# A state-space group loop re-cut into nine slots on every engine, with the decayed tokens made by VectorE

### What is the reference?

```python
proj = einsum('bsd,od->bso', rmsnorm(x) * norm_w, in_proj_w)   # 512 tokens, 8192 gate, 8192 hid, B, C, dt
hBC  = silu(causal_conv(hBC, conv_w, conv_b))                   # 4 taps along time
hid, B, C = split(hBC)                                          # 128 heads of 64, 8 groups of 16 heads
dt   = softplus(dt + dt_bias);  A_full = -exp(A_log) * dt
hc   = hid * dt                                                 # in chunks of 128 tokens, 2 for each of 2 sequences
L    = exp(segsum(A_full))                                      # within a chunk
Y_diag = (C B^T * L) hc
decay_states = exp(A_cs[..., -1:] - A_cs)                       # a chunk's tokens, decayed to its end
Y_off  = C (sum of B decay_states hc) exp(A_cs)                 # into the second chunk
y    = (Y_diag + Y_off + D * hid) * silu(gate)
y    = y * rsqrt(mean(y*y over the group) + eps) * gnorm_w
out  = x + y @ out_proj_w
```

### What does the change do?

All engine streams of the group loop are written as slots, nine to a group. In slot s TensorE projects pair s (slot 0: B and C; slot s: hid and gate of tile s-1), then runs the output matmuls of tile s-4, the transposes of tile s-1 and the y matmuls of tile s-2; a group's last tiles run in the next group's slots 0 to 2. `hcd` is now one VectorE product from `tr_ps` with `dtd_tok` = decay * dt, right behind `hc`; it was two GpSimd products from `hc`. The exponentials come in two batches of four tiles a group (slots 0 and 4), before in four of two. The off-diagonal B C products move to the second half of `tr_ps`, and the sums of squares, their mean and the four additions to `x_acc` to slot 2 of the next group. GpSimd still subtracts the even rows of `m_mat` and VectorE the odd ones.

```diff
+ABS_AT = {5: (0,), 6: (1,), 7: (2,), 8: (3, 4), 1: (5,), 2: (6,), 3: (7,)}
+ODD_AT = {4: (0,), 5: (1,), 6: (2,), 7: (3, 4), 0: (5,), 1: (6,), 2: (7,)}
+EXP_AT = {0: (0, 1, 2, 3), 4: (4, 5, 6, 7)}
+class Slot:
...
+    def tile(self, k):
+        u = self.s - k
+        if u >= 0:
+            return (self.g, u) if self.new and u < U else None
+        u += SLOTS
+        return (self.before, u) if self.before is not None and u < U else None
...
         @block.gpsimd
...
+            def slot(at, last=False):
+                if at.tile(3):
+                    gated_y(*at.tile(3))
+                if at.tile(2):
+                    off_matrix(*at.tile(2))
+                if at.tile(3):
+                    low_y(*at.tile(3))
+                    add_sq(*at.tile(3))
+                if at.new:
+                    for u in ODD_AT.get(at.s, ()):
...
+                            even_dif(at.g, u)
...
-                def decay(u):
-                    pool.wait_ge(hc_done, U * g + u + 1)
-                    for hh in range(2):
-                        ins = nc.gpsimd.tensor_tensor(
-                            hcd[:, u % 2, :, hh * HD:(hh + 1) * HD], hc[:, u % 2, 0:TT:2, hh * HD:(hh + 1) * HD],
-                            dec_tok[:, :, bass.ds(g * HG + 2 * u + hh, 1)].to_broadcast([P, NB, HD]), ALU.mult)
-                    ins.then_inc(hcd_done, 1)
...
         @block.scalar
...
+            def slot(at, early_rows=False, last=False):
...
+                elif one:
+                    tap_hid(*one)
...
+                    split_hi(g, 2 * s + 3)
+                if at.new and s == 1:
+                    silu_bc(g, 1)
+                if three:
+                    high_y(*three)
+                    scale_wo(*three)
...
+                elif one:
+                    silu_gate(*one)
...
+                    split_hi(g, 2 * s + 4)
...
+                elif one:
+                    silu_hid(*one)
+                if three:
+                    square(*three)
...
+                            magnitudes(g, u)
...
+                            exps(g, u)
...
         @block.vector
...
+                nc.vector.tensor_tensor(
+                    hcd[:, u % 2].rearrange("p b (h d) -> p b h d", h=2),
+                    tr_ps[:].rearrange("p (c h d) -> p c h d", c=TT, h=2)[:, 0:TT:2],
+                    dtd_tok[:, :, bass.ds(g * HG + 2 * u, 2)].unsqueeze(3).to_broadcast([P, NB, 2, HD]),
+                    ALU.mult).then_inc(hcd_done, 1)
...
+            def slot(at, last=False):
+                s, g = at.s, at.g
+                one, two, three = at.tile(1), at.tile(2), at.tile(3)
+                if three:
+                    within(*three)
+                if at.new and s == 2:
+                    pair_terms(g)
+                    dve.wait_ge(cb_done, 2 * g + 1)
+                if two:
+                    mix_head(two[0], 2 * two[1])
+                    mix_head(two[0], 2 * two[1] + 1)
+                if s == 2 and at.before is not None:
+                    mean(at.before, at.new)
+                if at.new and s == 2:
+                    off_terms(g)
+                if at.new and s == 0:
+                    conv_bc(g, 0)
+                elif one:
+                    conv_hid(*one)
+                if at.new and not (last and 2 * s + 3 >= HV):
+                    split_lo(g, 2 * s + 3)
+                if at.new and s == 0:
+                    conv_bc(g, 1)
+                if at.new and not (last and 2 * s + 4 >= HV):
+                    split_lo(g, 2 * s + 4)
+                if three:
+                    low_wo(*three)
+                if one:
+                    to_tokens(*one)
+                if s == 2 and at.before is not None:
+                    add_out(at.before)
+                if at.new:
+                    for u in ODD_AT.get(s, ()):
...
+                            odd_dif(g, u)
...
         @block.tensor
...
+            def slot(at):
+                s, g = at.s, at.g
+                if at.new:
+                    project(g, 2 * s)
+                if s == 2 and at.before is not None:
+                    sums(at.before, at.new)
+                if at.new and s == 2:
+                    off_products(g)
+                if at.new:
+                    project(g, 2 * s + 1)
+                if at.tile(4):
+                    out_proj(*at.tile(4))
+                if at.tile(1):
+                    transposes(*at.tile(1), at.before)
+                if at.new and s == 1:
+                    pair_products(g, at.before)
+                if at.tile(2):
+                    within(*at.tile(2))
```

More of the change, by code:

```diff
@@ L37, with __init__ @@
 PAIRS = U + 1
+SLOTS = PAIRS
+ABS_AT = {5: (0,), 6: (1,), 7: (2,), 8: (3, 4), 1: (5,), 2: (6,), 3: (7,)}
+ODD_AT = {4: (0,), 5: (1,), 6: (2,), 7: (3, 4), 0: (5,), 1: (6,), 2: (7,)}
+EXP_AT = {0: (0, 1, 2, 3), 4: (4, 5, 6, 7)}
+class Slot:
+    def __init__(self, s, g, before=None, new=True):
+        self.s, self.g, self.before, self.new = s, g, before, new
+    def tile(self, k):
[4 more added lines that the diff above has]
+        return (self.before, u) if self.before is not None and u < U else None
 WR = 3
@@ L100, in ssm_block @@
         acs_tok = sb("acs_tok", [P, TT, HEADS])
-        dec_tok = sb("dec_tok", [P, NB, HEADS])
+        dtd_tok = sb("dtd_tok", [P, NB, HEADS])
         w_raw = sb("w_raw", [P, WR, 2, KD, P])
@@ L245, in refill_tile @@
                     load_rows(g + 1, u)
-            refill_w(0, 3)
[L249 to L273, removed]
+            def slot(at, last=False):
+                s, g = at.s, at.g
+                if s + 4 < PAIRS:
+                    refill_w(g, s + 4)
+                elif not last:
+                    refill_w(g + 1, s + 4 - PAIRS)
+                if s in (4, 6):
+                    refill_wo(g, s // 2)
+                elif s == 8 and not last:
+                    refill_wo(g + 1, 0)
+                elif s == 1 and at.before is not None:
+                    refill_wo(g, 1)
+                if at.tile(3):
+                    refill_tile(*at.tile(3), last)
+            refill_w(0, 3)
+            for s in range(3):
+                slot(Slot(s, 0))
             with sp.Fori(0, GROUPS - 1) as g:
-                group(g, False)
+                for s in range(3, SLOTS):
+                    slot(Slot(s, g))
+                for s in range(3):
+                    slot(Slot(s, g + 1, g))
             for name, dst in (("wk", early.wk), ("ctxT", early.ctxT), ("wv", early.wv), ("wq", early.wq)):
                 sp.dma_start(dst, A[name]).then_inc(early.loaded, 16)
-            group(GROUPS - 1, True)
+            for s in range(3, SLOTS):
+                slot(Slot(s, GROUPS - 1), True)
             sp.wait_ge(vec_step, V["ln"])
@@ L293, in even_dif, with off_matrix @@
                                         ALU.subtract).then_inc(dif_even, 1)
+            def off_matrix(g, u):
+                pool.wait_ge(e_loaded[u % 2], 16 * (U // 2 * g + u // 2 + 1))
+                if u == 0:
+                    pool.wait_ge(cb_done, 2 * g + 2)
+                nc.gpsimd.tensor_tensor(off_mat[:, u % 2], off_mat[:, u % 2],
+                                        cb_off[:].unsqueeze(1).to_broadcast([P, 2, NB, P]), ALU.mult
+                                        ).then_inc(off_mat_done, 1)
@@ new lines, in gated_y, with low_y @@
+            def gated_y(g, u):
+                pool.wait_ge(within_done, U * g + u + 1)
+                pool.wait_ge(gate_done, U * g + u + 1 + 1)
+                nc.gpsimd.tensor_tensor(y_tmp[:, u % 2, :], y_tmp[:, u % 2, :], gate[:, u % 2, :],
+                                        ALU.mult).then_inc(gated, 1)
+            def low_y(g, u):
+                pool.wait_ge(y_hi_done, U * g + u + 1)
+                nc.gpsimd.tensor_tensor(y_lo[:, u % 2, :], y_tmp[:, u % 2, :], y_hi[:, u % 2, :].bitcast(F32),
+                                        ALU.subtract).then_inc(y_lo_done, 1)
@@ new lines, in add_sq @@
+            def add_sq(g, u):
+                pool.wait_ge(squared, U * g + u + 1)
+                if u:
+                    pool.wait_ge(sq_done, U * g + u + 1)
+                    nc.gpsimd.tensor_tensor(sq_sum[:], sq_sum[:], sq[:], ALU.add).then_inc(sq_done, 1)
+                else:
+                    nc.gpsimd.tensor_tensor(sq_sum[:].rearrange("p (c t) -> p c t", c=TT),
+                                            sq[:].rearrange("p (c t) -> p c t", c=TT),
+                                            ones[:].unsqueeze(1).to_broadcast([P, TT, P]), ALU.mult
+                                            ).then_inc(sq_done, 1)
@@ new lines, in slot @@
+            def slot(at, last=False):
[3 more added lines that the diff above has]
+                    off_matrix(*at.tile(2))
+                if at.tile(3):
+                    low_y(*at.tile(3))
+                    add_sq(*at.tile(3))
+                if at.new:
+                    for u in ODD_AT.get(at.s, ()):
```

(261 more changed lines are left out.)

### What did one profiled run look like?

The page is one execution under the profiler, slowest core; times in us unless marked ns, Lnnn a source line. Parts: engine busy times, 40 slices in busy tenths (PEclk is TensorE's granted clock), DMA queues, the critical chain, the costliest instruction groups (busy, mean ns, idle before and its releaser), DMA issues. The chain is left out here.

```text
span 1183.3 us, 18555 instructions
## 1 busy us (share of the span) xinstructions
PE 1023.3 (86%) x5842; PEld 709.7 (60%) x5842; DVE 874.2 (74%) x1168; ACT 637.7 (54%) x890; POOL 575.8 (49%) x514
## 2 busy tenths in 40 slices
PE   2489998998998899899899988989877788887996
PEld 1367776776777777677677767767642233334442
DVE  4778888888888888888888888888555678724423
ACT  1466667665667666676666576666401366640200
POOL 0258757766775686687577576667600000000000
PEclk9699999999999999999999999999988699998998
DMA  4524434343443343344244343632003611000000
GB/s 147 208 91 152 142 107 140 125 134 124 141 142 102 129 149 117 133 137 154 90 142 138 120 127 130 219 126 73 10 31 115 282 42 40 20 1 0 1 1 35
DMA packets 45457, 127.70 MB, mean 108 GB/s; under 512 B 7281, under 2 KB 13041, under 8 KB 44529
## 3 DMA queue, kind: packets, MB, share of 16 engines
q1 hardware_dynamic: 45424, 127.29, 32.1%
HBM read 123.46 MB, written 3.80 MB: 108 GB/s over the span
## 5 line engine op out<-in xcount | busy, mean ns | idle before, releaser
L770 PE MATMUL proj_ps<-h_hi,w_hi 128*128 128x512 f32 x576 | 229.5, 398 | 8.2 <-DVE w_lo L582 4.5
L770 PE MATMUL proj_ps<-h_lo,w_hi 128*128 128x512 f32 x576 | 226.2, 393 | 0.0
L770 PE MATMUL proj_ps<-h_hi,w_lo 128*128 128x512 f32 x576 | 226.2, 393 | 0.0
L592 DVE SCALAR_TENSOR_TENSOR conv_acc<-proj_ps,conv_w,conv_acc 128x510 f32<-128x510 f32 (+2 forms) x240 | 178.0, 742 | 57.7 <-ACT conv_acc L400 45.4
L582 DVE TENSOR_TENSOR w_lo<-w_raw,w_hi 128x512 fp32r<-128x512 f32 x144 | 167.1, 1162 | 57.2 <-ACT w_hi L394 57.2
L319 POOL TENSOR_TENSOR y_tmp<-y_tmp,gate 128x512 f32<-128x512 f32 x64 | 100.1, 1565 | 133.4 <-DVE y_tmp L626 133.4
L770 PEld LDWEIGHTS proj_ps<-h_hi,w_hi 128*128 128x128 f32 x576 | 109.2, 190 | 32.8 <-issue 10.3
L304 POOL TENSOR_TENSOR off_mat<-off_mat,cb_off 128x512 f32<-128x512 f32 x64 | 96.4, 1506 | 61.5 <-DVE cb_off L662 61.5
L770 PEld LDWEIGHTS proj_ps<-h_hi,w_lo 128*128 128x128 f32 x576 | 109.1, 189 | 23.9
L770 PEld LDWEIGHTS proj_ps<-h_lo,w_hi 128*128 128x128 f32 x576 | 109.4, 190 | 22.6
L829 PE MATMUL out_ps<-wo_hi,y_hi 128*128 128x512 f32 x256 | 112.2, 438 | 0.0
(11 more groups left out here) (232 smaller groups left out, 1823.8 us busy)
## 6 DMA issues: line engine op xcount, KB each, us to landing
w_raw<-in_w_main SPq DMA_DIRECT2D x72, 512.0 KB, 3.3
m_mat<-acs_rows SPq DMA_DIRECT2D x64, 512.0 KB, 4.7
wo_raw<-in_w_out SPq DMA_DIRECT2D x32, 512.0 KB, 3.3
off_mat<-exp_acs SPq DMA_DIRECT2D x64, 256.0 KB, 3.7
w<-in_w SPq DMA_DIRECT2D x2, 3072.0 KB, 17.5
q_st<-q_parts_d SPq DMA_DIRECT2D x48, 64.0 KB, 2.3
early_space<-in_ctxT SPq DMA_DIRECT2D x1, 2048.0 KB, 8.8
k_st<-k_parts_d SPq DMA_DIRECT2D x48, 32.0 KB, 1.8
```

The costliest lines, as they stand in the source:

```text
L592: ins = nc.vector.scalar_tensor_tensor(acc[:, :, k:], src[:, :, :SEQ - k], conv_w[:, col, KC - 1 - k], acc[:, :, k:], ALU.mult, ALU.add)
L770: ins = nc.tensor.matmul(ps[:], w[:, n % WR, k, :], h[:, k, :], start=k == 0 and i == 0, stop=k == KD - 1 and i == 2)
```

### How long did it take before?

| | before |
|---|---|
| median of 3 runs | 1190.43 us (1185.01 to 1191.05) |
| the profiled execution | 1185.07 us, its span 1183.3 us |
| TensorE busy (PE) | 1023.3 us (86%) |
| VectorE busy (DVE) | 874.2 us (74%) |
| ScalarE busy (ACT) | 637.7 us (54%) |
| GpSimd busy (POOL) | 575.8 us (49%) |
| DMA | 127.70 MB, mean 108 GB/s |
| mean granted TensorE clock | 0.962 of full speed |

### What was expected?

TensorE was taken to set the pace, its waits of 67 us over eight groups the most to win. About 3 us a group kept, 24 in all, less 4 for fill and drain: 1190 - 24 + 4 = 1170 us, range 1138 to 1198.

### Faster or slower?

About level: a run takes 0.38% more time than it did.

| | before | after |
|---|---|---|
| median of 20 runs each | 1188.79 us (1184.66 to 1191.53) | 1191.95 us (1185.74 to 1199.57) |
| the profiled execution, its span | 1185.07 us, 1183.3 us | 1189.20 us, 1187.4 us |
| busy: TensorE, VectorE | 1023.3, 874.2 us | 1034.4, 854.0 us |
| busy: ScalarE, GpSimd | 637.7, 575.8 us | 597.2, 484.7 us |
| mean granted TensorE clock | 0.962 | 0.939 |

The ratio is 1.0038, 95% interval 1.0023 to 1.0052: about 0.4 per cent slower. The three helper engines do less work and the whole gains nothing.

The account below looks back on a forecast made before the run.

Parts of the forecast that it names:

- the wait before the y matmuls: TensorE's wait for GpSimd's decayed tokens, 21.8 us in 700; the 3.1 us a group should go.
- the product on VectorE: VectorE gains eight products of 256 columns, about 0.41 us each by the PSUM copy, 3.3 us a group.
- the table loads: Fall from four pairs a group to two, which should take most of the 5.2 us before the transposes.
- the sum of what comes back: New TensorE waits, 3.5 us in slot 3 and 1.5 after exp batches, leaving about 3 us a group kept.
- The wait in slot 3: TensorE waits 3.5 us: VectorE has cb, cb_off and x_acc additions (2.7 us) in slot 2; slot 3 lacks out_proj.
- The waits behind the exponentials: 1.5 us of TensorE waiting a group after the two exp batches.
- Fill and drain: Deeper at the ends of the group loop, costing some 4 us.
- The danger that the prediction named: VectorE, slowed beside GpSimd, keeps 14 us idle beside 89 of work; group 103 us, time 1208 us; slower 0.20.
- the 36.1 us before the transposes: TensorE's waits there in 700 us of the group loop, read as all for `hid`.
- VectorE's 85.89 us: VectorE's busy time in a 100 us stretch of the group loop; about 89 us of work a group after.

### Why was the prediction wrong?

It said 1170 us, a gain of 20; the kernel took 1191.95. That lies within its range of 1138 to 1198, but the gain did not come. What bounds the kernel and what the change removes were read rightly. TensorE sets the pace; the wait before the y matmuls went from 21.8 to 0.0 us in 700; the product on VectorE was priced at 0.41 us and took 412 ns; the table loads halved. The step that failed is the sum of what comes back: 3.5 us of waiting in slot 3 and 1.5 after the two batches of exponentials, 5.0 us a pass, one turn of the group loop. The trace shows 9.4: 6.8 us of waits and 2.6 us of slow clock. Two terms of these 9.4 us were not in the sum at all.

- The wait in slot 3, priced at 3.5 us for the `x_acc` additions and the missing output matmuls, measured 3.13 us. With the additions alone moved it was 1.80 us, and with tile 4's rows moved and half of the last tile's output matmuls put there too, 0.44. The waits behind the exponentials, priced at 1.5, came to 0.95 in slot 1 and 0.18 in slot 5. Both mechanisms were right and their prices near.
- A wait of 2.5 us a pass in slot 8 was not seen. VectorE subtracts the rows of the next group's tile 4 in slot 7, the slot in which their load is issued. The DMA queue issues it behind a weight load that waits for a split of the same slot, and it lands 5.4 us later. In the table of slots in the diff every other tile is used one slot after its load, and tile 4 in the same one. With tile 4's difference a slot later, and its magnitudes with it, this wait was gone and the kernel took 1165.59 us instead of 1191.95.
- The clock was left out. In the kernel before it is 1.00 in all passes but the first; after, behind the waits of slots 3 and 8, TensorE is granted half of it, 1.2 instead of 2.4 GHz, for a few microseconds, and 2.6 us a pass are lost. Taking one wait away did not bring this back: with tile 4's difference moved or with the additions moved the loss was 2.6 us a pass still. It was gone only with both moves and the split of the output matmuls.
- Fill and drain were put at 4 us and cost 7.2: 4.9 in the first pass and 2.3 at the end. The blocks behind the loop took 1.4 us longer.

So 0.75 us a pass were kept instead of 3, and the ends took them and more. By the waits and the clock alone a pass would have grown, by 1.0 us: 9.4 came back and the 8.35 of the kernel before went. The rest of a pass, TensorE's work at full clock, fell from 92.5 to 90.8 us, which the prediction did not count; TensorE is stopped 4 times a pass instead of 12, but what brings this gain was not tested. The main cause of the outcome, a gain that did not come, is these two local waits and the slow clock behind them: with tile 4's rows a slot later, the additions in slot 3, and half of the last tile's output matmuls moved from slot 2 to slot 3, the kernel took 1142.76 us, 49 us less, with the same work on every engine.

The danger that the prediction named, VectorE slowed beside GpSimd to 103 us a pass, is real but did not bind here. VectorE's load fell from 85.89 to 83.25 us in 100 although it took on the products. Its splits (825 ns instead of 1170) and row differences (862 instead of 1629) began beside a running GpSimd operation less often, the splits 40 times in 100 instead of 89; its masks did so more often (1125 ns instead of 824). The danger binds in the old order: there the same product on VectorE made a pass 105.8 us and the kernel 1222.91 us. With the slots kept and the decay put back on GpSimd it took 1196.99 us. So the decay on VectorE needs the slots, as without them it costs 34 us. Whether the slots need the decay on VectorE is not shown: 1196.99 and 1191.95 us lie too close together, and the 1142.76 us were not tried with the decay on GpSimd.

Two readings in the prediction were a little off, and nothing hung on them. Of the 36.1 us before the transposes 28.0 were ended by `hid` and 8.0 by `cb_off`. And VectorE's 85.89 us are of 100; in a group of 100.8 they are 86.6, so with the products it had 89.9 us of work and not 89.

What stays open is the longer fill: its first pass has waits of 5.9 us in slot 1 and 1.8 in slots 2 and 3, behind magnitudes and exponentials on ScalarE. With tile 4's rows and magnitudes moved the wait in slot 1 fell to 4.2 us and the first pass from 105.4 to 98.1, under the 100.5 of the kernel before; with the other two moves beside it, it took 101.5. No other order of the fill was tried.

### What carries over to other kernels?

When work is re-cut into equal slots, check the odd slot first: the one with two items in a table, the one whose cover (here the output matmuls) is missing, the one where a load is issued and used at once. A wait of 3 us a pass weighs as much here as the whole planned gain, and its price had a second part, the slow clock behind it. And moving work off an engine also moves in time what that engine does next; price that by what then stands beside it.

### What did the runs show of the hardware?

VectorE operations whose two operands lie in SBUF have no fixed price. A split `w_lo` took from 676 to 1807 ns in the kernel after. One of 1.78 us in the kernel with GpSimd's decay taken out of the old order began at 309.93 us, while GpSimd's gating product ran from 309.56 to 311.15. The mean was 825 ns after, 1170 before, and 1508 with the old order and GpSimd's decay gone. The convolution, which reads one operand from PSUM, took 745, 742 and 741 ns in the same three kernels. The Trainium skill, SBUF — State Buffer, section "SBUF: two separate sides", says that VectorE and GpSimd share one pair of ports as an exclusive lock, held for a whole instruction by whichever starts first, and names VectorE operations with two SBUF inputs. The traces agree: splits that began while a GpSimd operation ran took 1044 ns on average in the kernel after, 1231 before and 1665 with the old order and GpSimd's decay gone; all others took 680 to 684. So the price depends on when GpSimd runs and not only on how much it does: in both kernels that lost the decay GpSimd was busy less (59 and 54 us in 100 instead of 69), and in one the splits were faster and in the other slower.

TensorE's clock fell to half behind a wait of 3.13 us and also behind one of 1.80 us in slot 3, when the additions had been moved: y matmuls of 0.94 and 1.07 us there, against 0.66 and 0.61 at full clock. The length of the wait alone does not decide it: in the kernel after, slot 8's waits of 2.87, 2.33 and 2.40 us in passes 3 to 5 were followed by no drop, and those of 2.71, 2.54 and 2.26 us in passes 2, 6 and 7 were. The Trainium skill, TensorE: Matmul & The Clock Gate, section "HAM oscillation — how this bites in real kernels", tells of a kernel that loses its clock anew at each wait of a loop. Slot 3 of the kernel after agrees, with 1.7 us lost behind it in each of passes 2 to 7; its slot 8 does not, with no loss in half of them.
